# Four kept pairs of a binary convolution laid out by half images, without the swapped copy

## The diff under test

Pairs 1, 3, 5 and 7 no longer get a swapped copy; pairs 9 and 11 still do (`SWAPPED = 2`). The four are convolved by `by_halves`, which puts the upper half of each image on partitions 0 to 63 and the lower half on 64 to 127; ScalarE's copy to `y_kept` writes that layout, and VectorE takes statistics of 8 chunks of 392 in place of 7 of 448. Their second load and their store use the same layout: per image two issues of 64 partitions, 6272 bytes a run, and each half is stored when it is ready. Signs of pair 1 are taken in one instruction, not two. For pairs 2 to 12 ScalarE sums 23 rows, not 26, and GpSimd adds blocks of 11 rows, not 10.

```diff
+    SWAPPED = RING - AGAIN
-    FOLD_SUM_ROWS = 26
-    FOLD_ROWS = 10
+    FOLD_SUM_ROWS = 23
+    FOLD_ROWS = 11
...
+    x_by_rows = x.rearrange("b c (u h) w -> b u c (h w)", u=2)
+    out_by_rows = out.rearrange("b c (u h) w -> b u c (h w)", u=2)
...
+        def swaps(k):
+            return keeps_conv(k) and k // 2 >= KEEPS - SWAPPED
...
             def store_kept(u):
                 n, half = KEPT_AT.get(u, (KEEPS, 0))
-                halved = n in (0, 1, KEEPS - 1)
-                if n >= KEEPS or half == 0 and not halved:
+                if n >= KEEPS:
                     return
...
+                if n < 2:
+                    store("kept", n, out_pairs[2 * kept_index(n) + 1], kept_x(n), half * HALF, (half + 1) * HALF)
+                    return
+                for u in range(2):
+                    sp.dma_start(out_by_rows[2 * (2 * kept_index(n) + 1) + half, u],
+                                 kept_x(n)[u * C:(u + 1) * C, half * HALF:(half + 1) * HALF]).then_inc(kept_stored, 16)
...
             def load_again(n, half):
-                pool.dma_start(kept_x(n)[:, some], x_pairs[2 * kept_index(n) + 1][:, some]).then_inc(
-                    loaded_again[n - 2][half], 16)
+                for u in range(2):
+                    pool.dma_start(kept_x(n)[u * C:(u + 1) * C, half * HALF:(half + 1) * HALF],
+                                   x_by_rows[2 * (2 * kept_index(n) + 1) + half, u]).then_inc(
+                        loaded_again[n - 2][half], 16)
...
-            dve.wait_ge(second_signs, 1)
-            swap_block(1, 0).then_inc(second_swapped, 1)
-            dve.wait_ge(signs_ready, 2)
-            swap_block(1, 1).then_inc(swapped_all, 1)
...
-            swap_both(3)
...
-                if i < KEEPS:
+                if swaps(k + 1):
                     swap_both(k + 1)
...
+            def by_halves(j, g, r):
+                for tap in range(TAPS * TAPS):
+                    first, second = PER_GROUP * g + r, PER_GROUP * g + 2 + r
+                    upper, lower = ROWS * (2 * g + r), HALF_ROWS + ROWS * (2 * g + r)
+                    here = signs[:, j]
+                    tile(0, 0, first, tap, windows(here, 0, upper, tap))
+                    tile(C, 0, second, tap, windows(here, C, upper, tap))
+                    tile(0, C, first, tap, windows(here, 0, lower, tap))
+                    last = tile(C, C, second, tap, windows(here, C, lower, tap))
+                return last
...
-                    elif k == 1:
-                        pe.wait_ge((second_swapped, swapped_all)[g], 1)
-                    elif g == 0 and keeps_conv(k):
-                        pe.wait_ge(swapped_all, k // 2 + 1)
+                    elif g == 0 and swaps(k):
+                        pe.wait_ge(swapped_all, k // 2 + 1 - (KEEPS - SWAPPED))
                     elif g == 0:
                         pe.wait_ge(signs_ready, k + 1)
```

More of the change, by code:

```diff
@@ L85, in binary_conv_block @@
     BN = 6
-    STATS = KEEPS * 7 + (PAIRS - KEEPS) * CHUNKS
+    STATS = SWAPPED * 7 + (PAIRS - SWAPPED) * CHUNKS
     SECTIONS = ((0, 3), (3, 7), (7, 11), (11, 15))
@@ L128, in binary_conv_block @@
         mv = sb("mv", [P, 2], F32)
-        tmp = sb("tmp", [P, 12], F32)
-        scale = sb("scale", [P, 1], F32)
-        shift = sb("shift", [P, 1], F32)
+        tmp = sb("tmp", [P, 14], F32)
+        scale, shift = tmp[:, 12:13], tmp[:, 13:14]
         last_y = y_kept[:, KEEPS - 1, :]
@@ L162, in binary_conv_block @@
         first_signs = sem("first_signs")
-        second_signs = sem("second_signs")
-        second_swapped = sem("second_swapped")
         section_done = sem("section_done")
@@ L181, in binary_conv_block @@
         kept_scaled = sem("kept_scaled")
+        kept_stored = sem("kept_stored")
         added_kept = sem("added_kept")
@@ L282, in store_kept @@
                 n, half = KEPT_AT.get(u, (KEEPS, 0))
-                halved = n in (0, 1, KEEPS - 1)
-                if n >= KEEPS or half == 0 and not halved:
+                if n >= KEEPS:
                     return
                 sp.wait_ge(added_kept, parts_before(n + 1) if half else FIRST_HALF if n == 0 else parts_before(n) + 1)
-                store("kept", n, out_pairs[2 * kept_index(n) + 1], kept_x(n), half * HALF if halved else 0,
-                      (half + 1) * HALF)
+                if n < 2:
[4 more added lines that the diff above has]
+                                 kept_x(n)[u * C:(u + 1) * C, half * HALF:(half + 1) * HALF]).then_inc(kept_stored, 16)
             for t in range(STEPS):
@@ L303, in _ @@
                     sp.wait_ge(done, 16)
-            sp.wait_ge(others_stored, 16 * (STEPS - 2 + 1 + KEEPS - 2 + 1))
+            sp.wait_ge(others_stored, 16 * (STEPS - 2 + 1))
+            sp.wait_ge(kept_stored, 16 * 4 * (KEEPS - 2))
         @block.gpsimd
@@ L327, in load_again @@
             def load_again(n, half):
-                some = slice(half * HALF, (half + 1) * HALF)
                 pool.wait_ge(place_stored[n - 2][half], 16)
-                pool.dma_start(kept_x(n)[:, some], x_pairs[2 * kept_index(n) + 1][:, some]).then_inc(
-                    loaded_again[n - 2][half], 16)
+                for u in range(2):
+                    pool.dma_start(kept_x(n)[u * C:(u + 1) * C, half * HALF:(half + 1) * HALF],
+                                   x_by_rows[2 * (2 * kept_index(n) + 1) + half, u]).then_inc(
+                        loaded_again[n - 2][half], 16)
             def scale_kept(n, part):
@@ L394, in keep_conv @@
                 act.wait_ge(conv_done, quarters(k, g))
-                nc.scalar.activation(chunks_of(y_kept[:, s, :], PER_GROUP * g, PER_GROUP),
-                                     banks_of(PER_GROUP * g, PER_GROUP), ACT.Copy).then_inc(banks_free[g], 1)
+                if swaps(k):
+                    to, banks = chunks_of(y_kept[:, s, :], PER_GROUP * g, PER_GROUP), banks_of(PER_GROUP * g, PER_GROUP)
+                else:
+                    to = y_kept[:, s, :].rearrange("p (a c f) -> p a c f", a=2, f=CHUNK)[:, :, 2 * g:2 * g + 2, :]
+                    banks = banks_of(PER_GROUP * g, PER_GROUP).rearrange("p (a c) f -> p a c f", a=2)
+                nc.scalar.activation(to, banks, ACT.Copy).then_inc(banks_free[g], 1)
             act.dma_start(w_in[C:P], w.rearrange("o i h w -> o (i h w)")).then_inc(w_loaded, 16)
@@ L421, in _ @@
             sum_part(1)
-            act.wait_ge(neg_total_ready, 2)
-            sign_rows(1, x_of(1), neg_total[:, 1:2], 0, HALF_ROWS + 1).then_inc(second_signs, 1)
-            sign_rows(1, x_of(1), neg_total[:, 1:2], HALF_ROWS + 1, H).then_inc(signs_ready, 1)
+            new_signs(1)
             sum_part(2)
@@ L549, in entries_before @@
             def entries_before(k):
-                return sum(7 if keeps_conv(q) else CHUNKS for q in range(k))
+                return sum(7 if swaps(q) else CHUNKS for q in range(k))
             early = BN * entries_before(SUMMED)
@@ L607, in kept_stats @@
                     dve.wait_ge(banks_free[0], 2 * s + 2)
+                if not swaps(2 * s + 1):
+                    for c in (2 * g, 2 * g + 1, 2 * g + 4, 2 * g + 5):
+                        nc.vector.bn_stats(stats_at(2 * s + 1, c), y_kept[:, s, c * CHUNK:(c + 1) * CHUNK])
+                    return
                 for c in chunks or KEPT_CHUNKS[g]:
@@ L715, in half_of_kept @@
                 if n >= 2:
-                    dve.wait_ge(loaded_again[n - 2][half], 16)
+                    dve.wait_ge(loaded_again[n - 2][half], 32)
                 if n == 0:
@@ L825, in _ @@
                         if t == 0 and g == 0:
-                            pe.wait_ge(swapped_all, KEEPS + 1)
+                            pe.wait_ge(swapped_all, SWAPPED + 1)
                             pe.wait_ge(low_swapped, 1)
@@ L830, in _ @@
                         elif t:
-                            pe.wait_ge(swapped_all, KEEPS + t + 1)
-                    elif k == 1:
-                        pe.wait_ge((second_swapped, swapped_all)[g], 1)
-                    elif g == 0 and keeps_conv(k):
-                        pe.wait_ge(swapped_all, k // 2 + 1)
+                            pe.wait_ge(swapped_all, SWAPPED + t + 1)
+                    elif g == 0 and swaps(k):
+                        pe.wait_ge(swapped_all, k // 2 + 1 - (KEEPS - SWAPPED))
                     elif g == 0:
                         pe.wait_ge(signs_ready, k + 1)
-                    conv = by_image if k >= PAIRS or keeps_conv(k) else by_rows
+                    conv = by_image if k >= PAIRS or swaps(k) else by_halves if keeps_conv(k) else by_rows
                     if 2 <= k <= PAIRS and not keeps_conv(k - 1):
```

## The program it belongs to

```python
xa = sign(group_norm(x, G=32))                 # groups of 2 channels
wc = clip(w - mean(w, axis=1), -1, 1)
wq = sign(wc) * mean(abs(wc), axis=(1, 2, 3))
y = conv2d(xa, wq, 3x3, padding=1) + b         # 64 -> 64 channels
y = (y - mean(y, (0, 2, 3))) * rsqrt(var(y, (0, 2, 3)) + 1e-5) * gamma + beta
return x + relu(y)
```

## The kernel as it stood

| what | value |
|---|---|
| median of 3 runs | 208.21 us |
| profiled execution, its own time | 209.51 us |
| its span in the trace | 207.7 us |
| TensorE (PE) busy | 167.5 us, 81% |
| VectorE (DVE) busy | 176.6 us, 85% |
| ScalarE (ACT) busy | 161.3 us, 78% |
| GpSimd (POOL) busy | 47.1 us, 23% |
| DMA | 58.61 MB, mean 282 GB/s |

### Profiler output for the unedited kernel

The page is one execution under the profiler, slowest core; times in us unless marked ns, Lnnn a source line. Parts: engine busy times, 40 slices in busy tenths (PEclk is TensorE's granted clock), DMA queues, the critical chain, the costliest instruction groups (busy, mean ns, idle before and its releaser), DMA issues.

```text
span 207.7 us, 8218 instructions
## 1 busy us (share of the span) xinstructions
PE 167.5 (81%) x3770; PEld 123.6 (60%) x3770; DVE 176.6 (85%) x314; ACT 161.3 (78%) x118; POOL 47.1 (23%) x42
## 2 busy tenths in 40 slices
PE   0598899969869999999999987968777579858710
PEld 0345686648648999766666655756656358556610
DVE  3699689999768799998998999899999997887950
ACT  2697899978759999999656279989997698968330
POOL 1005775564912300000000001326206001320000
PEclk9999999999999999999999999999999999999975
DMA  6999999999999700000000008999999999999795
GB/s 201 436 384 424 416 324 394 389 366 366 348 354 366 273 3 3 5 3 3 3 3 3 3 6 358 300 390 419 430 415 431 425 410 433 428 419 393 321 407 233
DMA packets 7442, 58.61 MB, mean 282 GB/s; under 512 B 1265, under 2 KB 1265, under 8 KB 4209
## 3 DMA queue, kind: packets, MB, share of 16 engines
q1 hardware_dynamic: 6176, 51.53, 61.9%
q0 software_dynamic: 1152, 6.42, 8.2%
q10 hardware_dynamic: 80, 0.15, 0.3%
HBM read 32.41 MB, written 25.69 MB: 280 GB/s over the span
## 4 chain that ended last, share of the span: by engine, by line
PE 39%; DVE 25%; ACT 13%; DMA 10%; issue 8%; POOL 1%; SPq 1%; DVEq 0%
PE ps L775 39%; DVE x_all L733 6%; DMA out_dram<-x_all 6%; ACT ps L489 5%; DMA x_all<-in_x_dram 4%; ACT signs L363 4%; DVE x_all L712 3%; DVE stats_stage L616 2%; DVE stats_stage L615 2%; DVE sums L515 2%; DVE swapped L533 2%; DVE swapped L532 2%; DVE stats_stage L609 2%; ACT y_kept L461 2%; DVE sums L511 1%
## 5 line engine op out<-in xcount | busy, mean ns | idle before, releaser
L775 PE MATMUL ps<-signs,w_taps 64*64 64x392 bf16 x2592 | 162.1, 328 | 20.2 <-DVE x_all L733 15.1
L775 PEld LDWEIGHTS ps<-signs,w_taps 64*64 64x64 bf16 x2592 | 114.4, 106 | 57.9 <-issue 27.0
L775 PE MATMUL ps<-swapped,w_taps 64*64 64x392 bf16 x1152 | 101.7, 328 | 3.0 <-issue 3.0
L363 ACT ACTIVATE signs<-x_all,neg_total 128x3136 bf16<-128x3136 f32 (+4 forms) x36 | 75.6, 2107 | 13.9 <-PE ps L775 10.7
L775 PEld LDWEIGHTS ps<-swapped,w_taps 64*64 64x64 bf16 x1152 | 65.8, 106 | 7.0 <-issue 2.5
L489 ACT ACTIVATE ps<-ps,shift,scale 128x1568 f32<-128x1568 f32 (+1 forms) x21 | 32.7, 1562 | 13.8 <-PE ps L775 12.5
L733 DVE TENSOR_TENSOR x_all<-x_all,ps 128x1568 f32<-128x1568 f32 (+1 forms) x21 | 35.8, 1710 | 3.6 <-ACT ps L489 3.1
L615 DVE BATCH_NORM_STATS2 stats_stage<-ps 128x6 f32<-128x392 f32 x40 | 22.7, 567 | 6.3 <-PE ps L775 5.7
L609 DVE BATCH_NORM_STATS2 stats_stage<-y_kept 128x6 f32<-128x448 f16 x42 | 23.4, 615 | 1.9 <-ACT y_kept L395 1.8
L616 DVE BATCH_NORM_STATS2 stats_stage<-ps 128x6 f32<-128x392 f32 x40 | 22.3, 556 | 0.0
L387 ACT ACTIVATE x_all<-x_all 128x1456 f32<-128x1456 f32 (+2 forms) x15 | 22.2, 1482 | 0.0
(11 more groups left out here) (64 smaller groups left out, 70.6 us busy)
## 6 DMA issues: line engine op xcount, KB each, us to landing
x_all<-in_x_dram SPq DMA_DIRECT2D x15, 1568.0 KB, 8.7
out_dram<-x_all SPq DMA_DIRECT2D x10, 1568.0 KB, 10.8
out_dram<-x_all SPq DMA_DIRECT2D x12, 784.0 KB, 6.8
x_all<-in_x_dram POOLq DMA_DIRECT2D x8, 784.0 KB, 12.9
x_all<-in_x_dram SPq DMA_DIRECT2D x2, 784.0 KB, 5.3
y_kept<-in_L_conv_w_dram ACTq DMA_DIRECT2D x1, 144.0 KB, 2.8
y_kept<-in_L_conv_w_dram SPq DMA_DIRECT2D x1, 144.0 KB, 3.3
params<-in_L_conv_b_dram SPq DMA_DIRECT2D x2, 0.2 KB, 5.7
```

Of the source, the lines that this page charges most:

```text
L363: return nc.scalar.activation(signs[:, j, first + 1:end + 1, 1:W + 1], x_pair[:, first * W:end * W].rearrange("p (h w) -> p h w", w=W), AC ...
L775: return nc.tensor.matmul(ps[col:col + C, bank, 0:CHUNK], w_taps[row:row + C, tap, :], rows, start=(tap == 0), stop=(tap == TAPS * TAPS - 1))
```

## Measured

The kernel now needs 3.8% more time.

The changed kernel took 216.35 us in the median of 4 runs (215.49 to 217.61), against 208.68 us for the kernel before in the same runs: a ratio of 1.038 with a 95% interval of 1.032 to 1.044. It is slower. Single executions of these kernels scatter by several us, the kernel before from 207.05 to 215.57 us in all, so each ratio compares only executions within 1.5% of their kernel's fastest.

A forecast was written before the change was run, and what follows sets the result against it. The prediction took TensorE to bound the first pass and transfers the second: 208.2 us less 4.5 us gained in the first pass plus 0.5 us for narrow stores gave 204.2 us, range 201.5 to 207.6.

The forecast's parts named there:

- Narrow stores were charged 0.5 us: Second pass: three whole-pair stores fall into runs half as long, issued for 64 partitions at a time; 0.5 us slower.
- the strongest way to the other side: Second pass: stores and reloads on 64 partitions move clearly slower, 6 us more, ending at 210 us; slower by over 2% 0.06.
- 4.5 us were to be gained in the first pass: First pass: TensorE's waits ahead of 60 us mostly vanish without four swaps; 4.5 us saved, as signs will sometimes arrive late.
- the 5.5 us of TensorE's waits: First pass, ahead of 60 us: 4.0 us without named releaser, taken as swapped-copy waits, 0.8 for statistics, 0.7 for first swap.
- GpSimd's larger blocks were held to be off the path: First pass: GpSimd's larger blocks were said to be off the path; no time was charged for them.
- The second pass is bound by transfers: Second pass: said to be bound by transfers, at DMA share 1.01 and 421 GB/s, with its bytes unchanged.
- The loads on 64 partitions: Second pass: reloads on 64 partitions in twice as many issues, feared with the stores; together 6 us more.

## Afterwards

### Why the prediction was wrong

**The main cause.** The changed kernel is slower because it stores four pairs in issues that read 64 partitions each. Put alone into the kernel before, these 16 stores made it 5.5% slower (220.72 us); the same number of stores of the same size from 128 partitions left it unchanged (ratio 0.999). With the same bytes stored from 128 partitions, the changed kernel took 206.84 us once and 211.26 to 212.14 us three times, in place of 215.49 to 217.61 us. In the second pass, which transfers bound, the queue of stores held the DMA engines 6.9 us longer for the same 25.69 MB (68.3 against 61.4 us), and the stores landed 12.1 us behind the last addition in place of 5.9 us. Against the same kernel with these stores from 128 partitions, narrow stores held the engines 5.3 us longer in the changed kernel (68.3 against 63.0 us) and 7.0 us longer in the kernel before (69.5 against 62.5 us).

The Trainium skill, page "SBUF — State Buffer", section "Door 1: The DMA port swizzle", says that partitions 0 to 63 reach only 8 of 16 ports and gives an asymptote of about 218 GB/s for them against 436 for all 128. By these figures of the Trainium skill, an estimate, the 6.42 MB of four pairs would take 29.5 us and not 14.7 us; the trace agrees in the direction, with 6.9 us more, about half of those 14.7 us more. The Trainium skill, page "DMA: Bandwidth & Descriptors", section "Rules for kernel authors", advises one transfer of 128 partitions over two on disjoint halves, and the kernel before with the 16 narrow stores (1.055) and with 16 wide ones (0.999) agrees with it. Whether it is the partitions as such that slow a narrow store, or how its rows lie in DRAM, no run here takes apart.

Point by point:

- *Narrow stores were charged 0.5 us.* This is the step that failed: in the profiled executions the second pass took 8.1 us longer (95.0 against 86.9 us), and the stores held the engines 6.9 us longer. The forecast priced them by bytes and length of run, which count for little here (as many stores from 128 partitions in runs of 3136 bytes left the time unchanged). It did name narrow stores as the strongest way to the other side, with 6 us, nearly the right size; but it set that against a gain of 4.5 us and so came to 210 us.
- *4.5 us were to be gained in the first pass.* In the profiled execution 1.5 us came (scale and shift first used at 119.31 us, not 120.83), and that is within the scatter: 117.78 to 121.11 us in four traces with the new first pass, 119.64 to 120.84 us in three with the old one. The reading behind the 4.5 us failed too. Of the 5.5 us of TensorE's waits, 4.0 us had no named releaser and were taken for waits on swapped copies, as one ended just behind a swap. But those three waits lie inside convolutions, 128 and 127 matmuls apart, two of them in pairs that take no swapped copy, and end 1.23 to 1.44 us behind a 16 KB transfer on the instruction queue, so they were very likely waits for instructions. In the changed kernel 2.3 us of that kind were left, and 1.9 us for statistics that VectorE took late, behind a wait of 3.1 us for rows that GpSimd added. Waits on swapped copies do exist: they were 0.7 us in the profiled execution before, and 4.9 us in another execution of the same first pass.
- *GpSimd's larger blocks were held to be off the path.* Open, with one trace against it. An addition of 11 rows takes about 1.49 us, one of 10 rows 1.37 us, two of them stand between a pair's load and its sums, and VectorE waited 6.5 us for them (4.1 + 2.4) from 5 to 70 us, 0.8 us before. With wide stores and loads, blocks of 10 rows and ScalarE's 26 rows put back, TensorE had no wait in that stretch after the first convolution began, and scale and shift were used at 116.13 us, 4.7 us ahead of the kernel before. But VectorE still waited 5.1 us for GpSimd there, and the times with 10 and 11 rows (0.988 and 0.992, with intervals of 0.011 to 0.021 to either side) don't tell them apart.
- *The second pass is bound by transfers.* Right, and it is why the narrow stores could cost so much.
- *The loads on 64 partitions.* They were feared together with the stores, and cost little if anything: with the loads put back on 128 partitions and the stores left narrow the ratio stayed at 1.032, and in the changed kernel the queue of loads held the engines for 17.3 us against 17.0 us before.

### What to carry to other kernels

Where transfers bound a stage, a layout that splits an image over partition halves has its price at the store: look at how many partitions one issue spans, not only at bytes and length of run. In the profile such a loss shows as a DMA share near 1.00 at fewer GB/s (376 against 424 here, from 170 to 190 us). Issues that take longer on the queue's engine came with it, but are no proof: with as many stores from 128 partitions some took 1464 ns, at 413 GB/s and no loss of time. Before a wait without a named releaser is priced, count where it falls: here what ended just before it misled, and the even distance of 127 or 128 matmuls between such waits told more. When a wait is removed, ask what the same engine would have waited for a moment later: of 5.5 us of waits 4.7 us were still there.

### What the runs showed of the hardware

A store's issue on SyncE is not of constant cost: it took 332 to 353 ns in the kernel before, but up to 2905 ns in the changed kernel, for its stores from 128 partitions too. With as many stores from 128 partitions it took up to 1464 ns.

TensorE can stand still for a transfer of its own. All 41 of its unnamed waits in the eight traces end 1.23 to 1.62 us behind the end of a 16 KB transfer on the instruction queue (q8), of which each trace has 29. That it waits for its next instructions is the likely reading, which no run tests.

TensorE's granted clock fell in the changed kernel behind a long wait of this kind in the second pass. It stood still for 3.50 us from 176.15 us, and then had the lower of its two levels of 1.2 and 2.4 GHz: 0.50 of full speed from 180 to 182 us, and full speed again from 183 us. In the first two of these stretches (columns as in the tables by stretch) the clock is a mean of both levels:

```profile
176.00:180.00 4.00, 0.50 (x8) 0.35 (x9) 3.75 (x3) 2.18 (x2) 1.60 (x1) 0.90 1.03 406
180.00:185.00 5.00, 5.00 (x94) 4.71 (x90) 4.31 (x6) 3.63 (x3) 1.87 (x1) 0.74 1.01 347
185.00:190.00 5.00, 4.41 (x108) 3.48 (x104) 3.71 (x5) 5.00 (x4) 0.00 (x0) 1.00 0.97 344
```

At a mean of 0.74 it finished 94 matmuls in 5.00 us; the kernel before finished 124 in 5.00 us at full clock (185 to 190 us). In the kernel before, the longest wait of TensorE in the second pass was 2.1 us, and its clock was 1.00 from 118 us to its last matmul at 198.3 us. So a long wait costs a little more than its own length. This is not peculiar to narrow stores: in the trace with these stores from 128 partitions (211.28 us) the clock was 0.87 from 170 to 190 us.
